# Making GpSimd's bias-and-mask sums of batch 0 earlier than its slots

**Profile.** One profiled execution on the slowest core, in us unless ns is written; L12 is line 12 of the kernel. 1 busy time (PEld: TensorE's weight loads), 2 busy tenths in 40 slices (PEclk: granted clock), 3 DMA queues, 4 the chain that ended last, 5 costly groups with the idle time before them and its releaser, 6 DMA issues.

```text
span 411.5 us, 10277 instructions
## 1 busy us (share of the span) xinstructions
PE 386.1 (94%) x3500; PEld 347.8 (85%) x3500; DVE 290.7 (71%) x1036; ACT 284.8 (69%) x873; POOL 304.4 (74%) x417
## 2 busy tenths in 40 slices
PE   7587987989999999999999999999999999889996
PEld 7576875969899898989899888988898989768995
DVE  2857686677976789477976688477966685567654
ACT  3487696577884878477975879487966796477132
POOL 4299889478985799759976799569965898477243
PEclk9889996999999999999999999999999999989999
DMA  7572601000100110010000110011000010000000
GB/s 225 198 299 105 211 20 45 12 2 2 29 2 15 41 30 0 2 53 4 28 1 16 40 30 2 1 53 30 2 2 20 9 27 2 14 15 25 2 27 25
DMA packets 13058, 17.15 MB, mean 42 GB/s; under 512 B 2384, under 2 KB 11344, under 8 KB 12880
## 3 DMA queue, kind: packets, MB, share of 16 engines
q1 hardware_dynamic: 12432, 15.78, 11.8%
q10 hardware_dynamic: 576, 0.73, 0.5%
HBM read 14.41 MB, written 2.10 MB: 40 GB/s over the span
## 4 chain that ended last, share of the span: by engine, by line
PE 74%; POOL 11%; DVE 5%; issue 4%; ACT 2%; DMA 2%; POOLq 1%; SPq 0%; DVEq 0%
PE G_ps L1093 16%; PE G_ps L1095 14%; PE G_ps L1094 14%; PE S_ps L1190 11%; PE O_ps L1223 10%; PE T_ps L1205 8%; POOL score L476 4%; POOL score L515 3%; DMA wkv_raw<-in_wkv 2%; POOL bias L465 1%; POOL y_l L506 1%; PE G_ps L1113 1%; DVE score L927 1%; PE T_ps L1231 1%; ACT wq_h L682 1%
## 5 line engine op out<-in xcount | busy, mean ns | idle before, releaser
L644 ACT ACTIVATE score<-score,neg_max 128x129 f32<-128x129 f32 (+1 forms) x256 | 113.3, 447 | 10.8 <-DVE neg_max L927 10.1
L476 POOL TENSOR_TENSOR score<-maskrow,bias 128x386 f32<-128x386 f32 x128 | 119.0, 952 | 1.7
L927 DVE CUSTOM_DVE_ANT_0 score<-S_ps,score 128x129 f32<-128x129 f32 (+1 forms) x256 | 76.2, 353 | 40.2 <-PE S_ps L1190 40.0
L515 POOL TENSOR_SCALAR score<-score,rdenom 128x128 f32<-128x128 f32 (+1 forms) x128 | 68.2, 544 | 27.7 <-DVE rdenom L935 26.3
L653 ACT ACTIVATE score<-score,rdenom 128x128 f32<-128x128 f32 (+1 forms) x128 | 51.1, 448 | 29.0 <-DVE rdenom L935 29.0
L1205 PE MATMUL T_ps<-ident,score 128*128 128x128 f32 x384 | 54.2, 278 | 7.5 <-POOL score L515 7.4
L1205 PEld LDWEIGHTS T_ps<-ident,score 128*128 128x128 f32 x384 | 43.7, 143 | 10.1 <-issue 9.0
L1223 PE MATMUL O_ps<-pT,v_live 128*64 128x256 f32 (+1 forms) x512 | 51.3, 345 | 0.0
L644 ACT ACTIVATION_READ_ACCUMULATOR score<-score,neg_max 128x1 f32 x256 | 48.5, 190 | 0.0
L1190 PE MATMUL S_ps<-k_h,q_h 64*128 64x130 f32 (+1 forms) x256 | 43.0, 332 | 5.4 <-DVE neg_max L927 3.6
L1223 PEld LDWEIGHTS O_ps<-pT,v_live 128*64 128x64 f32 x512 | 33.0, 142 | 15.5 <-issue 5.5
(11 more groups left out here) (112 smaller groups left out, 1123.7 us busy)
## 6 DMA issues: line engine op xcount, KB each, us to landing
xs<-in_x SPq DMA_DIRECT2D x8, 256.0 KB, 2.9
scratch<-in_q SPq DMA_DIRECT2D x4, 512.0 KB, 3.3
scratch<-in_s SPq DMA_DIRECT2D x4, 512.0 KB, 5.2
scratch<-in_x SPq DMA_DIRECT2D x8, 256.0 KB, 2.7
out_rows<-out_sb SPq DMA_DIRECT2D x16, 128.0 KB, 1.7
bias<-in_bias_rows SPq DMA_DIRECT2D x1, 1544.0 KB, 7.9
scratch<-in_wo SPq DMA_DIRECT2D x2, 512.0 KB, 3.7
bias<-in_bias_rows SPq DMA_DIRECT2D x1, 772.0 KB, 9.8
```

Source lines behind the costliest of these rows:

```text
L476: g.tensor_tensor(score[:, h % RING, :], maskrow[:, :], bias[:, h, :], ALU.subtract).then_inc(score_bias, 1)
L515: i = g.tensor_scalar(score[:, s, c:c + w], score[:, s, c:c + w], rdenom[:, s, qt:qt + 1], 1.0, ALU.mult, ALU.mult)
L644: a.activation(score[:, s, c:c + w], score[:, s, c:c + w], ACT.Exp, bias=neg_max[:, s, qt:qt + 1], scale=-1.0, accum_out=denom[:, s, qt:qt ...
L927: v.tensor_tensor_reduce(out=score[:, s, c:c + w], in0=S_ps[i][:, s0:s0 + w], in1=score[:, s, c:c + w], scale=1.0, scalar=3.0e38, op0=ALU. ...
```

**Starting point.**

| what | value |
|---|---|
| time, median of 3 runs (lowest to highest) | 417.13 us (412.66 to 417.38) |
| time of the profiled execution | 413.3 us |
| span in its profile | 411.5 us |
| TensorE busy | 386.1 us, 94% |
| GpSimd busy | 304.4 us, 74% |
| VectorE, ScalarE busy | 290.7 us (71%), 284.8 us (69%) |
| mean granted TensorE clock | 0.979 of full speed |

**Task.**

```python
# B = 8 batches, N = 256 rows, DIM = 256, H = 16 heads, DH = 64, F = 1024
xn = layernorm(x, g_in)
q, kv = (xn @ Wq) * DH ** -0.5, xn @ Wkv
k, v = concat(null_k, kv[..., :DH]), concat(null_v, kv[..., DH:])
sim = einsum('bhid,bjd->bhij', q, k) + concat(null_col, attn_bias)     # bias: H x N x N
sim = where(causal_mask, neg, sim)                                     # same for every batch
sim = where(mask_p[:, None, None, :], sim, neg)                        # keys, by batch
a = layernorm((softmax(sim) @ v) @ Wo, g_out)
h = layernorm(a) * ln_gamma + ln_beta
x = x + a + 0.5 * (silu(h @ w1 + fc1_bias) @ w2 + fc2_bias)            # w1, w2 dequantised
```

**Patch.**

`bias_scores` of pairs 0 to 3 of batch 0 all run before GpSimd's first slot; pairs 4 to 7 are made in slots 2 to 5. Slots 0, 1 and 6 of batch 0 have no sum. Slot 7 and all later batches are as they were. Two waits at the start of batch 1 (the load of the residual rows, and the first normalised attention row of VectorE) no longer ask for the low part of the last piece of weights, but for its dequantisation.

```diff
+FIRST_SUMS, SUMS_IN_SLOT = 4, {2: 4, 3: 5, 4: 6, 5: 7}
...
 # sync engine, load of the residual rows, batch 1
-                        chunk_split(sp, 7)
+                        sp.wait_ge(chunk_deq, 4)
...
 # GpSimd
                     convert_mask(0)
-                    bias_scores(0, 0)
+                    for p in range(FIRST_SUMS):
+                        bias_scores(0, p)
                     return
                 for p in range(PAIRS):
                     if attends(b):
-                        if p < PAIRS - 1:
+                        if isinstance(b, int) and b == 0 and p < PAIRS - 1:
+                            if p in SUMS_IN_SLOT:
+                                bias_scores(b, SUMS_IN_SLOT[p])
+                        elif p < PAIRS - 1:
                             bias_scores(b, p + 1)
                         elif inside(b, 0, B - 2):
                             convert_mask(b + 1)
...
 # VectorE, attention_norm(0, 1)
-                        chunk_split(dve, 7)
+                        dve.wait_ge(chunk_deq, 4)
```

**Effect.** Run time went up by 0.6%.

The change makes the kernel slightly slower. Over 22 executions of each on the same chips the median is 416.38 us against 413.30 us before; the ratio is 1.006, with a 95% interval of 1.0034 to 1.0085, so about 2.5 us. The profiled execution took 416.38 us with a span of 414.6 us, 3.1 us longer than the span before. Single executions of either kernel spread over some 6 us (410.59 to 417.52 before, 412.67 to 418.82 after), with the granted TensorE clock. The ratios here leave out executions more than 1.5% above the fastest of their kernel.

What follows compares the result with a forecast made beforehand. GpSimd was taken to bound batch 0 and TensorE everything from batch 1 on. Moving 5.2 us of sums, less 1.8, gave about 3.5 us off 417.13: 413.6, taken as 413.0 us, range 408.0 to 416.8.

Steps and rivals of the forecast that it cites:

- GpSimd binds batch 0, busy 9.71 of 10 us, so that some 3.5 of 5.2 us come off: Batch 0, about 21 to 66 us: GpSimd limits it, so moving 5.2 us of sums gains about 3.5 us.
- The sums move out of slots 1 and 2: Batch 0: the sums of pairs 2 and 3 leave slots 1 and 2, 2.62 us a pair with edges, 5.24 together.
- They go into 7.29 us of idle time, done near 19.8 us: Before 20.91 us: both pairs fit GpSimd's idle time after the bias lands at about 14.5 us, done near 19.8 us.
- Not all of 5.2 us comes off, since the other engines bind: Batch 0: ScalarE and VectorE have only 2.3 us per 10 free, so about 3.5 of 5.2 us is gained.
- the term taken off for them, 1.8 us: Before slot 4's normalisation GpSimd already waits 1.80 us for VectorE's reciprocals; this is subtracted from the 5.2 us.
- The relaxed waits are worth nothing: The two relaxed waits bring no visible gain, since what they release is used slots later.
- What is won in batch 0 comes off the end one for one: From batch 1 on TensorE is full, 50.00 of 50.00 us, so microseconds won earlier shorten the whole kernel equally.
- The way named for a slower kernel: Before slot 0: the bias lands some 3 us later, slot 0 starts 2 us late, the kernel takes about 418.5 us.
- From the median of 417.13 us, 3.5 us less: Whole kernel: starting from a median of 417.13 us, the gain of 3.5 us gives 413.6 us, taken as 413.0.

**Why the prediction was wrong.**

The main cause of the loss is that the 7.29 us in which GpSimd sat idle were not free. VectorE spends part of them on the low parts of the query weights, instructions with both inputs in SBUF, and GpSimd's sums read SBUF at the same time. These four instructions took 3.91 us after the change instead of 2.64, and the first score instruction, on which all of batch 0 hangs, came 1.27 us later. With spare copies of the same GpSimd work put there in the kernel before, its order unchanged, they took 3.69 us and the kernel was slower by a ratio of 1.0086 (1.005 to 1.0122); with those sums left out of the changed kernel they were back at 2.64 us and the ratio to before was 1.0008 (0.9968 to 1.0049).

The Trainium skill has this in "SBUF — State Buffer", section "Who interferes with whom": "A DVE instruction with two SBUF inputs contends with a GpSimd instruction that reads SBUF". The traces here agree, 3.39 to 3.91 us against 2.64. It also says there that an instruction of VectorE with at most one SBUF input, outside the 2-port perf modes, does not contend; the score instruction, with one input in PSUM, agrees: it took 0.28 us beside GpSimd's sums and 0.29 without. Another with one SBUF input did lose (an operation on the row buffer row_sb, 0.90 us beside GpSimd's sums against 0.28 alone); whether it ran in such a mode no trace here shows. The section "SBUF: two separate sides" of the same page says that the one that starts first has the port for its whole instruction and that the other fully blocks. The single instructions agree but for 0.3 us of each at most: a sum of GpSimd that started beside a low part of wq ended 0.84 us after it, the next low part 0.56 us after that sum, and the next sum 0.72 us after that part, where alone a sum takes 0.87 to 1.01 us and a part 0.75. Together, from 16.44 to 21.07 us, the two engines needed 4.63 us for what takes 2.29 us on VectorE and about 3.5 us on GpSimd when alone.

Point by point:

- "GpSimd binds batch 0, busy 9.71 of 10 us, so that some 3.5 of 5.2 us come off." This step failed. Busy was taken for binding. With the work of two pairs (5.2 us) left out altogether, the stages between the first score and batch 1 took 15.23, 11.61 and 19.87 us, against 15.23, 11.61 and 19.84 with it. In the kernel before, GpSimd's sums of pair 3 in slot 2 ended at 33.59 us and the reciprocal that the next step also needs at 33.61: two chains of the same length. The chain that ended last did run over GpSimd from 20.91 us on; without the sum of slot 1 that slot's normalisation came 1.4 us earlier, and the other chain, from scores to exponentials, query jobs, their copies on ScalarE and VectorE, and back, held slot 2 at the same time. In slot 6 GpSimd already waited. Where it kept its sum, in slots 2 to 5, no run shows what it could have given.
- "The sums move out of slots 1 and 2." True of pairs 2 and 3, but not of the slots, by the diff itself. Slot 2 made pair 3 before and makes pair 4 now; the slots that lose a sum are 1 and 6. In slot 6 GpSimd's wait for the reciprocal went from 0.81 to 3.42 us, the 2.6 us of one pair: removed from an engine that already waited.
- "They go into 7.29 us of idle time, done near 19.8 us." The bias landed when it was expected (edges at 14.63 us, 14.5 forecast). The work took 6.33 us (0.77 + 1.83 + 1.14 + 2.59), not 5.24, and ended at 21.07 us. What it did to VectorE was put at nothing; it is 1.27 us in the profile, the first score instruction of batch 0.
- "Not all of 5.2 us comes off, since the other engines bind." The direction was right; the term taken off for them, 1.8 us, was too small: it should have been all of the 5.2 us. The 1.8 us was GpSimd's wait in slot 4, which keeps a sum; slots 1 and 6, which lose one, were not looked at.
- "The relaxed waits are worth nothing." Nothing speaks against it: alone they gave a ratio of 1.0012 (0.9966 to 1.0058).
- "What is won in batch 0 comes off the end one for one." Not shown one for one: from batch 1's first normalisation to the end it is 346.1 us after and 346.3 before, but 343.1 us in the profile with the spare sums, which reached batch 1 4.7 us late and ended 1.5 us late. The granted clock behind batch 0 differs between executions by as much as the change is worth.
- The way named for a slower kernel was a late landing of the bias. It came from elsewhere.
- "From the median of 417.13 us, 3.5 us less." The start was 3.8 us too high: over 22 executions the kernel before has 413.30 us. That the measured 416.38 lies in the range of 408.0 to 416.8 is luck, since a loss was measured where a gain was forecast.

What stays open is the second half of the loss. The direct delay is 0.8 to 1.3 us, and the medians differ by about 3. With it goes a lower granted clock, 0.971 against 0.977 on the mean of the executions. At an equal clock less is left: at 0.979 the executions after the change took 412.9 us on the mean (4 of them) and those before 412.2 (15), at 0.975 415.2 (5) and 414.1 (12). So about 1 us, the size of the direct delay, is there at the same clock, and the rest goes with the clock: by the same figures 0.004 of it is worth 1.9 us before, and 0.006 thus 2 to 3 us, an estimate. Why the clock is lower is not shown. A delay of VectorE alone, with GpSimd idle, gave 0.971 and a ratio of 1.0048 (1.0011 to 1.0086), so the late start and not the contention as such may bring it. In the profiled executions 1.5 us lie near 38 to 42 us, where TensorE ran at half speed behind a gap; that a later first slot makes this gap more likely was seen in five profiles against one of three, and is not shown, and the kernel before has a half-speed stretch of its own in batch 1. The clock right at the start is not it: with TensorE kept busy there by spare transposes the mean clock rose to 0.976, and the kernel stayed at 1.0061.

**What to carry to other kernels.**

Idle time of GpSimd is not free while VectorE runs instructions with two SBUF inputs; before work is moved there, look at what VectorE runs in the same microseconds and whether that is on the path. A busy share of 97% in a stretch does not say that less work there makes the stretch shorter: look at the very slots that lose work, read the start of each consumer and what released it, and remember that two chains can end within 0.02 us of each other. A kernel with the work simply left out, run a dozen times, shows about what moving it could bring at most.

**What was not expected of the hardware.**

GpSimd lost too, but unevenly: pair 2's sums, already running when VectorE's instructions began, kept their 1.83 us, and those of pair 3, started in their midst, took 2.59 us against 1.84. Its edges lost too (1.14 us against 0.78), though they read a single tensor.

Single executions of one program on one core differ by up to 2% (409.68 to 417.73 us for the kernel before), and with them the mean granted clock of TensorE, which is at full (2.4 GHz) or half (1.2 GHz) by stretches. Over the 22 executions after, a mean clock of 0.979 went with 412.7 to 413.2 us and 0.967 with 416.6 to 417.8. A difference of half a per cent needs many executions of each kernel: the first three of each had medians of 417.13 us before and 415.98 after, which looks like a gain.
